# Gated memory by another order of products: queries through the memory's weights, raw context in scores and read, gate weights folded on the chip

**Trace summary.** One profiled execution on the slowest core, in us unless ns is written; L12 is line 12 of the kernel. 1 busy time (PEld: TensorE's weight loads), 2 busy tenths in 40 slices (PEclk: granted clock), 3 DMA queues, 4 the chain that ended last, 5 costly groups with the idle time before them and its releaser, 6 DMA issues.

```text
span 781.9 us, 13323 instructions
## 1 busy us (share of the span) xinstructions
PE 695.7 (89%) x5560; PEld 547.7 (70%) x5560; DVE 408.9 (52%) x814; ACT 354.2 (45%) x702; POOL 107.1 (14%) x140
## 2 busy tenths in 40 slices
PE   7698898789999899999886969977899999999995
PEld 5576675547987677689774857754497967667984
DVE  2637826645764745252356394375655756443424
ACT  3503253466442466554253124524664335665424
POOL 0100000362000132300001000005700002332000
PEclk9989999688999999999997988987799999999998
DMA  7042000020103000050400020000220400000000
GB/s 287 20 178 81 2 2 29 1 75 21 55 21 142 1 2 1 1 189 1 168 27 1 1 81 2 2 28 1 75 74 2 156 7 1 1 2 1 1 0 28
DMA packets 6843, 34.55 MB, mean 44 GB/s; under 512 B 1536, under 2 KB 3072, under 8 KB 5248
## 3 DMA queue, kind: packets, MB, share of 16 engines
q1 hardware_dynamic: 5344, 26.85, 9.3%
q10 hardware_dynamic: 1440, 6.86, 2.4%
HBM read 32.66 MB, written 1.05 MB: 43 GB/s over the span
## 4 chain that ended last, share of the span: by engine, by line
PE 73%; DVE 18%; ACT 6%; issue 2%; DMA 0%; DVEq 0%; ACTq 0%; SPq 0%
PE ps_A L898 4%; PE ps_B L898 4%; PE ps_A L683 4%; PE ps_B L683 3%; PE ps_B L861 3%; PE ps_A L861 3%; PE ps_B L975 2%; PE ps_B L696 2%; PE ps_A L696 2%; PE ps_A L975 2%; DVE max_B L1620 2%; PE ps_A L1025 2%; PE ps_B L1025 2%; PE ps_A L1013 2%; PE ps_B L1013 2%; PE ps_A L649 2%
## 5 line engine op out<-in xcount | busy, mean ns | idle before, releaser
L1620 DVE TENSOR_REDUCE max_A<-ps_A 128x2 f32<-128x512 f32 x64 | 40.2, 685 | 21.6 <-PE ps_A L824 12.1
L1620 DVE TENSOR_REDUCE max_B<-ps_B 128x2 f32<-128x512 f32 x64 | 40.4, 685 | 20.3 <-PE ps_B L824 11.4
L544 POOL TENSOR_TENSOR xv_B<-big_B 128x256 f32<-128x256 f32 x24 | 18.5, 778 | 226.0 <-ACT big_B L1302 113.1
L544 POOL TENSOR_TENSOR xv_A<-big_A 128x256 f32<-128x256 f32 x24 | 17.6, 743 | 209.2 <-ACT big_A L1306 107.8
L861 PE MATMUL ps_B<-q_B,kz_B 64*128 64x256 f32 (+1 forms) x320 | 33.4, 315 | 7.2 <-ACT big_B L1306 4.0
L1137 ACT ACT_TABLE_LOAD x29 | 37.2, 1283 | 0.5
L861 PE MATMUL ps_A<-q_A,kz_A 64*128 64x256 f32 (+1 forms) x320 | 32.8, 315 | 5.0 <-ACT big_A L1306 4.2
L861 PEld LDWEIGHTS ps_B<-q_B,kz_B 64*128 64x128 f32 (+1 forms) x320 | 24.3, 197 | 17.6 <-ACT big_B L1306 7.0
L683 PE MATMUL ps_B<-q_B,kz_B 128*128 128x256 f32 x264 | 36.2, 299 | 0.5 <-DVE kz_B L1532 0.3
L683 PEld LDWEIGHTS ps_B<-q_B,kz_B 128*128 128x128 f32 x264 | 34.3, 202 | 2.6 <-issue 1.4
L683 PE MATMUL ps_A<-q_A,kz_A 128*128 128x256 f32 x264 | 35.1, 295 | 1.1 <-DVE q_A L1511 1.1
(11 more groups left out here) (379 smaller groups left out, 1693.2 us busy)
## 6 DMA issues: line engine op xcount, KB each, us to landing
ffn_w<-in_l1m SPq DMA_DIRECT2D x2, 3072.0 KB, 11.1
ffn_w<-in_l2f SPq DMA_DIRECT2D x2, 3072.0 KB, 10.7
attn_w<-in_l1a SPq DMA_DIRECT2D x2, 2048.0 KB, 10.5
v_B<-in_l1d ACTq DMA_DIRECT2D x2, 1408.0 KB, 6.1
v_A<-in_l1d ACTq DMA_DIRECT2D x2, 1408.0 KB, 5.9
attn_w<-in_l2q SPq DMA_DIRECT2D x2, 1024.0 KB, 5.2
attn_w<-in_l2q SPq DMA_DIRECT2D x4, 512.0 KB, 4.9
v_A<-in_gm SPq DMA_DIRECT2D x2, 512.0 KB, 5.0
```

The lines of the kernel that those rows point to most:

```text
L544: nc.gpsimd.tensor_tensor(L.key_sums(a, i), p[:, 0:S], p[:, S:2 * S], ALU.add)\
L1620: last = nc.vector.tensor_reduce(mx[:, :, h], L.ps[:, h % 4, :].rearrange("p (q k) -> p q k", q=ST), AX.X, ALU.max)
```

**Timings so far.**

| what | us |
|---|---|
| median of 3 runs | 784.29 (783.54 to 785.41) |
| profiled execution | 783.74 |
| its span in the trace | 781.9 |
| PE busy in the span | 695.7 |
| DVE busy | 408.9 |
| ACT busy | 354.2 |
| mean granted TensorE clock, share of full speed | 0.938 |

**Reference program.**

```python
memory_proj = jnp.einsum('bme,de->bmd', memory, W_mem)
scores = jnp.einsum('bnd,bmd->bnm', hidden_states, memory_proj) / jnp.sqrt(jnp.float32(D))
attn = jax.nn.softmax(scores, axis=-1)
memory_context = jnp.einsum('bnm,bmd->bnd', attn, memory_proj)
gate_input = jnp.concatenate([hidden_states, memory_context], axis=-1)
gate = jax.nn.sigmoid(jnp.einsum('bnf,df->bnd', gate_input, W_gate) + b_gate)
fused = hidden_states + gate * memory_context
return _rmsnorm(fused, norm_w)
```

**Change tried.** By associativity, x (C W')' is (x W) C', and a (C W') is (a C) W', with C the context, W the memory's weights and a the probabilities. The kernel after uses both, so the memory is never projected:

- `turn_memory` (after's L605): two transposes make the context's other layout.
- `turn_weights` (L616): two transposes of the memory's weights, by lane A alone, in each pass for layer 0 and once for layer 3.
- `fold_weights` (L628): two products, memory weights into the context half of the gate's weights, as often as `turn_weights`.
- `gm_queries` (L643): two products, x through the turned memory weights.
- `gm_scores` (L651): two products with the raw context.
- `gm_gate_of_x` (L680): four products. `gm_turn` (L661): four transposes, as before. `gm_read` (L670): two products, raw context by probabilities.
- `gm_gate_and_context` (L687, L692): two products of folded weights and read, then two of memory weights and read, which give the context.

An instance is now 14 products and 6 transposes, and there are three foldings (2 products, 2 transposes each). On ACT the 128x512 copies of the projected memory and context become 128x256 copies (turned memory L1192, queries L1197, read L1223), and the turned and folded weights are saved (L1202, L1209, L1210). The fuse on DVE reads the context from PSUM, with no copy of it. SP's waits in the seam go from the projected memory to `gm_scores` of layer 3. All four tables of `ORDER` are new; two lines of PE's:

```diff
@@ ORDER @@
     "PE": [
-        2, 2, 2, 2, 1, 1, 1, 1, 2, 2, 1, 1, 2, 1, 1, 8, 6, 1, 1, 3, 1, 2, 1, 4, 2, 1, 1, 1, 2, 1, 1, 3, 2,
+        0, 1, 2, 1, 1, 1, 4, 3, 1, 1, 1, 2, 2, 1, 2, 1, 1, 1, 1, 7, 5, 1, 2, 3, 1, 2, 1, 2, 2, 2, 1, 1, 1,
...
@@ SP @@
-                    sp.wait_ge(*A.mem_done.at(it - 1, 4))
+                    sp.wait_ge(*A.gm_scores.at(it - 1, 2))
                     context(A, it)
...
-                    sp.wait_ge(*B.mem_done.at(it - 1, 4))
+                    sp.wait_ge(*B.gm_scores.at(it - 1, 2))
                     context(B, it)
@@ PE @@
-                def memory_projection(L, g):
...
+                def turn_memory(L, g):
+                    if g == 0:
+                        pe.wait_ge(L.ctx_in.sem, it * 16 + 16)
+                        if it == 0:
+                            pe.wait_ge(const_in.sem, 48)
+                    else:
+                        pe.wait_ge(*L.added.at(it, 4))
+                    for kt in range(ST):
+                        last = nc.tensor.transpose(L.half(0, 1, kt * P, (kt + 1) * P), L.ctx[:, kt * P:(kt + 1) * P],
+                                                   ident)
+                    last.then_inc(L.mem_done.sem, 1)
+                    yield
...
+                def fold_weights(L, g):
+                    if g == 0:
+                        pe.wait_ge(weights_in["gm0"].sem, it * 16 + 16)
+                    pe.wait_ge(*fold_saved.at(fold(it, g), 1))
+                    turned = L.chunk(L.big2, 2) if g else wt_first
+                    for c in range(DC):
+                        last = mm(L.half(1, 1), turned[:, c * P:(c + 1) * P],
+                                  w(gm_weights(g), GM_GATE, DC + c, 0, D, D), start=(c == 0), stop=(c == DC - 1))
+                    last.then_inc(fold_done.sem, 1)
+                    yield
+                def gm_queries(L, g):
...
+                    pe.wait_ge(*L.mem_saved.at(it, 2 * g + 1))
+                    for c in range(DC):
+                        last = mm(L.half(0, 0), turned_weights(g)[:, c * P:(c + 1) * P], L.chunk(x, c),
+                                  start=(c == 0), stop=(c == DC - 1))
+                    last.then_inc(L.mem_done.sem, 1)
+                    yield
...
+                def gm_gate_of_x(L, g):
+                    x = L.xin if g == 0 else L.x
+                    pe.wait_ge(*fold_saved.at(fold(it, g), 2))
...
+                def gm_gate_and_context(L, g):
+                    pe.wait_ge(*L.gm_context_saved.at(it, g + 1))
...
@@ DVE @@
                     dve.wait_ge(*L.gate_saved.at(it, g + 1))
-                    step.done(tt(L.xl[:], L.xl[:], L.xv[:], ALU.mult))
+                    dve.wait_ge(*L.gate_done.at(it, 2 * g + 2))
+                    step.done(tt(L.xl[:], L.xl[:], L.ps[:, 0, :], ALU.mult))
                     step.done(tt(L.xl[:], L.xl[:], x[:], ALU.add))
```

More of the change, by code:

```diff
@@ L584, in memory_projection, with turn_weights @@
+                def turn_weights(L, g):
                     if g == 0:
                         pe.wait_ge(weights_in["gm0_mem"].sem, it * 16 + 16)
-                        pe.wait_ge(L.ctx_in.sem, it * 16 + 16)
                     else:
                         pe.wait_ge(weights_in["gm1"].sem, 16)
-                        pe.wait_ge(*L.added.at(it, 4))
-                    weights = gm_weights(g)
                     for c in range(DC):
-                        last = mm(L.half(0, c), weights[:, GM_MEM + c * P:GM_MEM + (c + 1) * P], L.ctx[:, 0:S],
-                                  start=True, stop=True)
@@ L594, in memory_projection @@
-                    last.then_inc(L.mem_done.sem, 1)
+                        last = nc.tensor.transpose(L.half(1, 0, c * P, (c + 1) * P),
+                                                   gm_weights(g)[:, GM_MEM + c * P:GM_MEM + (c + 1) * P], ident)
+                    last.then_inc(fold_done.sem, 1)
                     yield
-                    for kt in range(ST):
-                        last = mm(L.half(1, kt), L.ctx[:, kt * P:(kt + 1) * P], weights[:, GM_MEM:GM_MEM + D],
-                                  start=True, stop=True)
+                def fold_weights(L, g):
[6 more added lines that the diff above has]
+                                  w(gm_weights(g), GM_GATE, DC + c, 0, D, D), start=(c == 0), stop=(c == DC - 1))
+                    last.then_inc(fold_done.sem, 1)
+                    yield
@@ L626, in gm_turn, with gm_read @@
                     yield
-                def gm_context(L, g):
-                    pe.wait_ge(*L.mem_saved.at(it, 2 * g + 2))
+                def gm_read(L, g):
                     pe.wait_ge(*L.gm_turned_saved.at(it, g + 1))
-                    for c in range(DC):
-                        for kt in range(ST):
-                            last = mm(L.half(0, c), L.chunk(L.big2, 2 + kt, c * P, (c + 1) * P),
-                                      L.chunk(L.big, 2 + kt), start=(kt == 0), stop=(kt == ST - 1))
+                    for kt in range(ST):
+                        last = mm(L.half(0, 0), L.big2[:, kt * P:(kt + 1) * P], L.chunk(L.big, 2 + kt),
+                                  start=(kt == 0), stop=(kt == ST - 1))
@@ L653, in gm_gate_rest @@
-                def gm_gate_rest(L, g):
-                    gm_gate(L, g, 0, range(DC, 2 * DC))
+                    pe.wait_ge(*fold_saved.at(fold(it, g), 2))
+                    for c in range(DC):
+                        for f in range(DC):
+                            mm(L.half(1, c), w(gm_weights(g), GM_GATE, f, c * P, (c + 1) * P, D), L.chunk(x, f),
+                               start=(c == 0 and f == 0), stop=False, skip_group_check=True)
+                        yield
+                def gm_gate_and_context(L, g):
+                    pe.wait_ge(*L.gm_context_saved.at(it, g + 1))
+                    for c in range(DC):
+                        last = mm(L.half(1, c), gm_weights(g)[:, GM_FOLD + c * P:GM_FOLD + (c + 1) * P],
+                                  L.chunk(L.xv, 0), start=False, stop=(c == DC - 1), skip_group_check=True)
+                    last.then_inc(L.gate_done.sem, 1)
@@ L655, in gm_gate_rest @@
                     yield
-                    gm_gate(L, g, 1, range(2 * DC)).then_inc(L.gate_done.sem, 1)
+                    for c in range(DC):
+                        last = mm(L.half(0, c), gm_weights(g)[:, GM_MEM + c * P:GM_MEM + (c + 1) * P],
+                                  L.chunk(L.xv, 0), start=True, stop=True)
+                    last.then_inc(L.gate_done.sem, 1)
                     yield
@@ L1104, in batch @@
                 yield from layer_norm_sum(L, 1)
-                yield from memory_projection(L, 1)
+                if it == 0 and L.t == 0:
+                    yield from turn_weights(L, 1)
+                yield from turn_memory(L, 1)
+                if it == 0 and L.t == 0:
+                    yield from fold_weights(L, 1)
                 yield from sum_squares(L, 5)
@@ L1351, in gated_memory @@
                 def gated_memory(g):
+                    yield from gm_queries_save(L, g)
+                    if g == 0 and L.t == 0:
+                        yield from folded_save(L, 0)
                     yield from gm_exp(L, g)
@@ L1388, in batch @@
                 yield from w1_hi(L, 1)
+                if it == 0 and L.t == 0:
+                    yield from turned_weights_save(L, 1)
                 yield from memory_save(L, 1)
+                if it == 0 and L.t == 0:
+                    yield from folded_save(L, 1)
                 yield from rstd(L, 5)
```

96 lines of the change are left out of this document (56 added, 40 removed), and 43 rows, old and new, of the table ORDER.

**Outcome.** The kernel now needs 1.3% less time.

The changed kernel takes 773.13 us (median; 772.10 to 773.65) against 784.18 before: a ratio of 0.9869, 95% interval 0.9843 to 0.9896. It is faster by 1.3%, 2.2 us more than the forecast of 775.3, and near the rival in which the clock stays high over the seam (772.7). The profiled execution took 772.78, its span is 771.0.

The account below looks back on a forecast made before the run. TensorE was busy 89%, but lanes' chains were taken to count in start, seam and end. Start -0.4, seam -2.8, end -5.2, bodies 0 sum to -8.4: 775.3 us, own range 772 to 778.5, wider range 769.0 to 783.5.

Parts of the forecast that it names:

- the rival in which the clock stays high over the seam: Seam between the passes: TensorE's clock doesn't fall, seam -5.4, sum -11.0, time 772.7; chance 0.15.
- What bounds it: Whole kernel: TensorE busy 89% of the span; in the three short gated-memory stretches, lanes' chains count, products only a floor.
- The start: Start of the kernel: ten products less buy almost nothing against late start and low clock; gain 0.4.
- The landing at 7.1: Start: lane B's context lands at 7.1 us, so TensorE's first row begins 2.9 later than before.
- The seam's chain: Seam: down products end about 372.05, pass 1 queries at 394.0, second sum of squares 412.7; 5.4 gained at high clock.
- The 0.65 ahead of it: Before the seam: B's memory products, replaced by transposes, leave the way to A's last latent attention read; 0.65 gained.
- The clock in the seam: Seam: TensorE nearly idle from 386.65 to 394.0, clock falls for some 5 us, 2.6 lost; seam -2.8.
- The pairs near 394: Seam, pass 1 query products: pairs of about 2 us expected at low clock; 1.03 would show the forecast wrong.
- The end: Last stretch: shorter down products and lane B chain, fuse at 768.6 against 773.78; -5.2, bounds -3.9 to -6.
- the 755.3: End: time at which B's down products end; the row waiting for them stood at 758.66 before, 3.2 gained.
- The bodies: Two long stretches, layers 1 and 2 up to the last latent attention: 0, and 3 either way for both.
- The floor (768.0): Whole kernel: all 15.7 us of removed TensorE time on the path, added waits hidden, time 768.0; chance 0.05.

**Why the prediction was right, point by point.**

- **What bounds it: right.** PE's share stayed at 89%, and only the three stretches with the gated memory got shorter for a reason that the runs bear out.
- **The start: right in its chain, mis-sized in one term.** From the first row to the second sum of squares I had 23.3 us, and it took 23.2. The landing at 7.1 was the term that was off: it was 6.36, and the start gained 1.27 for 0.4. In the six later runs with the same order of loads it was between 6.12 and 6.89, so this much is the spread of a landing; all seven lie below 7.1.
- **The seam's chain: right to 0.4 us at each link.** The down products came 0.3 later than forecast; 0.2 of it is a slip in the sum, whose own terms give 372.25 and not 372.05. The 0.65 ahead of it was there too: from the norm's sum (334.28 after) to the output product (338.56) are 4.28, where the products stood 4.92 (333.09 to 338.01) before.
- **The clock in the seam: right that it can fall, wrong that it does, and somewhat too dear.** This is the step that failed in the profiled execution. I put a fall and its 2.6 into the sum and 0.15 on the rival without it. The pairs near 394 take 1.10, which is the sign that I had named for being wrong. The clock falls in some executions and not in others with the same instructions; it costs 1.7 to 2.2 where it does.
- **The end: right, in part by balance.** -4.67 for -4.55. Up to the row that waits for B's down products it gained 2.45. The terms that I listed give 2.4 in this cut, the 755.3 that I wrote 2.7, so 755.3 is a slip of 0.3. From that row to the fuse it gained 1.85 for 1.8. The last 0.37, behind the fuse, I had not seen.
- **The bodies: outside my working, inside my bounds.** I took 0 and 3 either way. Against the forecast of this cut the first body was 2.5 longer and the second 1.5 shorter. The first has a reason, the new order, shown by the run with the other one. For the second none is shown, and under the same order it came out anywhere from 300.6 to 305.0 in other kernels' profiles.
- **What made the sum good.** The clock's 2.6 that didn't come and the start's 0.9 were 3.5 on one side, the bodies' 1.0 net on the other: 2.5 in the span. That the bodies' misses, 2.5 and -1.5, went opposite ways is luck, and so is it that the clock held in the execution profiled.
- **The floor (768.0) is not reached**, as said: of 15.7 us of PE time 10.9 came off the span, the start returning most of its share.

What stays open: why the fall of the clock, in the seam's gap and in the bodies, differs between executions with the same instructions there, and how much of each median it makes.

**What to carry to other kernels.**

Where lanes wait for their own chains, price a change by what it takes from the chain (here a copy and the longer gate behind it) and not by products saved: ten products and the copies ahead of them were worth 9 to 13 us, two to three times the products' own time. TensorE left idle at a stage's end can pay again at the next stage's begin through its clock (a pair of products 2.05 for 1.10 here); work that nobody reads can hold it up, but look in the other stages whether the gain stays. When a change brings a new order for parts that it doesn't touch, time that order by itself.

**What the runs showed of the hardware.**

- Transposes in f32 hold TensorE's clock at its high level as products do: 1.00 granted from 39 to 59 us behind gaps filled with them, 0.84 behind open ones. Twenty took 2.35 us, 0.11 each without the tail of 0.17 that a row holds.
- The one-hot positions (two operations of 128x256 on DVE) took 2.24 us at 29.44 in the changed kernel and 0.61 at 16.34 when moved. At the first place GpSimd cleared a buffer beside them (GpSimd's timeline, then the two operations with their least, median and longest time in ns, changed kernel), at the second it was idle:

```profile
29.67 1.85 POOL L570 MEMSET v_A<- 128x2048 f32 x1 [0.70 <-DVE probs_A L1551]
```

```profile
L1486 DVE TENSOR_SCALAR ffn_w<-ffn_w,const x2: 347/1160/1974, 29.4 to 29.7; 128x256 f32<-128x256 int32 x2
```

The first, begun ahead of the memset, took its 0.35 us. The second took 1.97 and ended at 31.68, 0.16 behind the memset (31.52). In the kernel before and in the run with all gaps filled and the other body order, the pair also took 2.24 and ended 0.15 behind the memset. The operations on two tensors beside lane B's memset (27.16 to 28.97) kept their 0.69. So such an operation seems to wait for a memset that has begun; no run moved the memset alone.
